# Earlier splits of the down weights, a block plan in two parts, and later routing weights in a Flamingo-style layer

### Which function is being tuned?

```python
x = x + tanh(g_xattn[0]) * gated_mlp_by_token_id(layernorm(x))
x = x + tanh(g_ffn[0])   * ternary_int8_mlp(layernorm(x))
x = x + tanh(g_xattn[1]) * int8_cross_attention(layernorm(x), ctx)
x = x + tanh(g_ffn[1])   * moe_block(layernorm(x))

def moe_block(hidden_states):                       # B=4, S=256, H=256, NH=16, E=16, I=176
    x = rmsnorm(hidden_states, ln1_w)
    ...                                             # causal attention, 16 heads of 128
    hid = hidden_states + attn_out
    x2 = rmsnorm(hid, ln2_w).reshape(-1, h)
    probs = softmax(x2 @ gate_w.T)
    top_w, top_i = top_k(probs, 4)
    top_w = top_w / sum(top_w)
    gu = einsum('th,eih->tei', x2, w1)
    act = silu(gu[..., :I]) * gu[..., I:]
    down = einsum('tei,ehi->teh', act, w2)
    routed = einsum('te,teh->th', wfull, down)
    shared = silu(sg) * su @ sh_down_w.T
    return hid + routed + shared
```

### Which lines change?

Seven down-weight slots instead of three are split by the end of the attention stage (steps 58 to 62, 64 and 65, against 66 to 68), and none in the first shared units. Slots 7 to 17 are split among the routed blocks, against 9 to 17. The gate and up pieces are split every 5/3 steps instead of every second. The value pieces of the last batch are made in steps 47 to 54 instead of every second step from 46 to 60, which also lets the down weights be loaded from step 54 on. The table for the plan is built in step 56, in another place of memory. The plan is cut in two functions, read in units 6 and 7, and its result in unit 8 instead of 7. The routing weights of the last batch are made three units before the end. On GpSimd the row halves and the residuals of the last batch come between the routed blocks, and the first four low halves of the down weights come before the scatter of the third batch.

```diff
--- before.py
+++ after.py
@@ -112,7 +112,7 @@
             return arm[0:HALF, dn_at + 2 * D * s:dn_at + 2 * D * s + 2 * D]
 
 
-        DN_EARLY, DN_IN_D, DN_FIRST = 7, 3, 9
+        DN_EARLY, DN_IN_D, DN_FIRST = 7, 7, 7
 
         def dn_rows(s):
 
@@ -141,7 +141,7 @@
         actE = arm[:, 2976:3328].rearrange("p (r n) -> p r n", r=2)
         aT = arm[0:HALF, 3328:3840].bitcast(fp16).rearrange("p (r l n) -> p r l n", r=2, l=2)
         hot = arm[:, 6912:7680].rearrange("p (j e) -> p j e", e=E1)
-        tri16 = arm[:, 7680:7936].rearrange("p (a b) -> p a b", a=E1)
+        tri16 = front[:, 2048:2304].rearrange("p (a b) -> p a b", a=E1)
         plan = arm[:, 7936:8208].rearrange("p (a b) -> p a b", b=E1)
         dplan = arm[:, 8208:8304].rearrange("p (a b) -> p a b", a=2)
         vvp = arm[:, 8304:8336].rearrange("p (a b) -> p a b", a=2)
@@ -166,9 +166,9 @@
         SPLIT_AT = {0: ("v", 2), 1: ("v", 3), 2: ("q", 1), 3: ("q", 2), 4: ("q", 3),
                     5: ("o", 0), 7: ("o", 1), 9: ("o", 2), 11: ("o", 3)}
         for n in range(CH):
-            SPLIT_AT[14 + 2 * n] = ("gu", n)
+            SPLIT_AT[14 + 5 * n // 3] = ("gu", n)
         for s in range(DN_IN_D):
-            SPLIT_AT[B * NH + 2 + s] = ("dn", s)
+            SPLIT_AT[B * NH - 6 + s + (s >= 5)] = ("dn", s)
         SPLIT = {key: n for n, key in enumerate(ORDER)}
 
         def raw_piece(kind, n):
@@ -366,7 +366,8 @@
             if i == 0:
                 return [(kind, 0, u) for kind in "TV" for u in range(TB)]
 
-            todo = [("V", c, u) for c in range(B) for u in range(NV) if i == NH * c + 2 * u - 2]
+            todo = [("V", c, u) for c in range(B) for u in range(NV)
+                    if i == (NH * c + 2 * u - 2 if c < B - 1 else NH * c - 1 + u)]
             if b + 1 < B and h in (11, 13):
                 todo.append(("T", b + 1, (h - 11) // 2))
             return todo
@@ -379,8 +380,8 @@
 
         STEPS = B * NH + 5
 
-        LATE_AT = {2: [("X", B - 1, 0), ("X", B - 1, 1)], 3: [("G", B - 1, 0)], 5: [("R", B - 1, 0), ("N", 0, 0)],
-                   7: [("Q", 0, 0)]}
+        LATE_AT = {2: [("X", B - 1, 0), ("X", B - 1, 1)], 3: [("G", B - 1, 0)], 5: [("R", B - 1, 0)],
+                   6: [("N", 0, 0)], 8: [("Q", 0, 0)]}
         LATE = [key for n in sorted(LATE_AT) for key in LATE_AT[n]]
         VO_ORDER = vo_plan()
 
@@ -624,11 +625,10 @@
                 hi, lo = (xT2[:, l, :, P * t:P * t + P] for l in range(2))
                 nc.gpsimd.tensor_tensor(lo, full, hi, ALU.subtract).then_inc(e_pool_side, 1)
 
-            def residual(b):
-
-                for t in range(TB * b, TB * b + TB):
-                    pool.wait_ge(e_act_side, ACT_SIDE["hs", t])
-                    nc.gpsimd.tensor_tensor(xs[:, t, :], xs[:, t, :], hid[:, t, :], ALU.add).then_inc(e_pool_side, 1)
+            def residual(t):
+
+                pool.wait_ge(e_act_side, ACT_SIDE["hs", t])
+                nc.gpsimd.tensor_tensor(xs[:, t, :], xs[:, t, :], hid[:, t, :], ALU.add).then_inc(e_pool_side, 1)
 
             def dn_lo(s):
 
@@ -671,20 +671,21 @@
                     if k == JOB["E", TB * b + TB - 1]:
                         for u in range(TB):
                             x_lo(TB * b + u)
-                        residual(b)
+                        for u in range(TB):
+                            residual(TB * b + u)
+                        if b == B - 2:
+                            for s in range(4):
+                                dn_lo(s)
                         scatter_rows(b)
                 if k == JOB["E", TB * (B - 2) + TB - 1]:
-                    for s in range(DN_IN_D):
+                    for s in range(4, DN_IN_D):
                         dn_lo(s)
-            for s in range(DN_IN_D, 7):
-                dn_lo(s)
             scatter_rows(B - 1)
-            for s in range(7, DN_FIRST):
-                dn_lo(s)
-            for u in range(TB):
-                x_lo(TB * (B - 1) + u)
-            residual(B - 1)
             for r in range(BLOCKS):
+                if r in (4, 6):
+                    x_lo(TB * (B - 1) + r // 2 - 2)
+                if r in (8, 10):
+                    residual(TB * (B - 1) + r // 2 - 4)
                 pool.wait_ge(e_yr, r + 1)
                 nc.gpsimd.indirect_dma_start(
                     ytab, bass.IndirectOffsetOnAxis(ap=dstI[:, r:r + 1], axis=0), yb[:, r % XB, :],
@@ -1114,7 +1115,12 @@
                 step(V.tensor_scalar(tiles, tiles, MAGIC, None, ALU.add))
                 step(V.tensor_scalar(tiles, tiles, MAGIC, 1.0, ALU.subtract, ALU.max))
                 step(V.tensor_tensor(plan[:, 0:E1, :], tri16, tiles[:, None, :].broadcast_to([P, E1, E1]), ALU.mult))
-                step(V.tensor_reduce(ends, plan[:, 0:E1, :], AX.X, ALU.add))
+                run(V.tensor_reduce(ends, plan[:, 0:E1, :], AX.X, ALU.add))
+
+            def e_columns():
+
+                tiles, ends, after = plan[:, E1, :], vvp[:, 0, :], vvp[:, 1, :]
+                settle()
                 step(V.tensor_scalar(after, ends, jcol[:, 0:1], None, ALU.is_le))
                 run(V.tensor_reduce(pcol[:, 0:1], after, AX.X, ALU.add))
                 step(V.tensor_tensor_reduce(out=junk[:, :], in0=after, in1=tiles, scale=1.0, scalar=0.0,
@@ -1330,6 +1336,9 @@
                     d_qk_lo(i)
                 if i == 6:
                     ln_diagonals()
+                if i == G - 8:
+                    run(V.tensor_tensor(tri16, iota16[:, :, None].broadcast_to([P, E1, E1]),
+                                        iota16[:, None, :].broadcast_to([P, E1, E1]), ALU.is_ge))
                 for key in vo_step(i, True):
                     vo_read(key)
                 if 1 <= i <= G:
@@ -1409,13 +1418,15 @@
                     t = T - TB + u
                     if n in (0, 1):
                         (e_square, e_scale)[n](t)
-                if n == 1:
-                    run(V.tensor_tensor(tri16, iota16[:, :, None].broadcast_to([P, E1, E1]),
-                                        iota16[:, None, :].broadcast_to([P, E1, E1]), ALU.is_ge))
-                if n in (4, 8, 9):
-                    {4: e_route, 8: e_weights, 9: e_chosen}[n](B - 1)
+                if n == 4:
+                    e_route(B - 1)
+                if n == UNITS_N - 3:
+                    e_weights(B - 1)
+                    e_chosen(B - 1)
                 for key in LATE_AT.get(n, ()):
                     vo_read(key)
+                if n == 7:
+                    e_columns()
                 if 3 <= n and UNITS[n - 3][0] == "S" and UNITS[n - 3][2] == 1:
                     shared_out(n - 3)
                 if n + 2 < UNITS_N and UNITS[n + 2][0] == "R":
@@ -1763,8 +1774,6 @@
                     expert_out(n - 3)
                 if n + 2 < UNITS_N and UNITS[n + 2][0] == "R":
                     expert_x_hi(UNITS[n + 2][1])
-                if n < DN_FIRST - DN_IN_D:
-                    split_hi("dn", DN_IN_D + n)
                 if 2 * HEAD + 1 <= n < 2 * HEAD + 1 + EX - DN_FIRST:
                     split_hi("dn", DN_FIRST + n - 2 * HEAD - 1)
                 if n < UNITS_N:
```

### What does the profiler show before the change?

One profiled execution on the slowest core, in us unless ns is written; L12 is line 12 of the kernel. 1 busy time (PEld: TensorE's weight loads), 2 busy tenths in 40 slices (PEclk: granted clock), 3 DMA queues, 4 the chain that ended last, 5 costly groups with the idle time before them and its releaser, 6 DMA issues. The chain is left out here.

```text
span 795.5 us, 15926 instructions
## 1 busy us (share of the span) xinstructions
PE 645.0 (81%) x4873; PEld 500.4 (63%) x4873; DVE 628.7 (79%) x2137; ACT 446.8 (56%) x1107; POOL 175.6 (22%) x218
## 2 busy tenths in 40 slices
PE   4788246888887866789999899989999677999990
PEld 3555123666676753558877777878787455677770
DVE  6668579999997784868788888787878587988866
ACT  1832126878777852546555555646565534855652
POOL 4432401111000010000001041103013451444445
PEclk9979657999999985989999999999999888999995
DMA  9601199800300053000010020112113321344445
GB/s 330 228 25 41 59 313 351 256 7 9 114 7 8 1 212 106 28 1 1 25 31 27 28 84 28 28 35 77 36 33 107 107 86 31 125 131 132 132 160 184
DMA packets 50159, 74.04 MB, mean 93 GB/s; under 512 B 5213, under 2 KB 42045, under 8 KB 48925
## 3 DMA queue, kind: packets, MB, share of 16 engines
q1 hardware_dynamic: 43644, 59.09, 23.4%
q0 software_dynamic: 4560, 12.72, 4.5%
q10 hardware_dynamic: 1872, 1.21, 0.5%
HBM read 39.44 MB, written 33.56 MB: 92 GB/s over the span
## 5 line engine op out<-in xcount | busy, mean ns | idle before, releaser
L657 POOL TENSOR_TENSOR rstd<-powin,nhalf 128x1 f32<-128x1 f32 x51 | 36.6, 723 | 352.5 <-DVE powin L723 283.4
L2076 PE MATMUL bank<-arm 128*128 128x256 f16 x768 | 98.7, 280 | 2.3 <-DVE arm L1136 2.3
L1454 ACT COPY arm<-bank 128x512 f32<-128x512 f32 (+5 forms) x135 | 70.8, 565 | 44.2 <-PE bank L1840 30.9
L2076 PEld LDWEIGHTS bank<-arm 128*128 128x128 f16 x768 | 77.1, 100 | 20.5 <-issue 3.8
L1704 ACT ACTIVATE armW<-bank 128x512 f16<-128x512 f32 x64 | 38.2, 598 | 82.8 <-PE bank L2076 82.8
L2302 PE MATMUL bank<-arm 128*128 (+1 forms) x378 | 69.6, 322 | 1.1 <-issue 0.4
L1530 ACT ACTIVATE arm<-arm,nmC 128x256 f32<-128x256 f32 x128 | 57.2, 506 | 10.9 <-DVE nmC L988 10.1
L1980 PE MATMUL bank<-arm 128*68 128x128 f32 x512 | 61.7, 274 | 0.6 <-ACT arm L1454 0.6
L689 POOL DMA_INDIRECT ytab<-arm x47 | 45.2, 963 | 69.7 <-ACT arm L1758 69.7
L1980 PEld LDWEIGHTS bank<-arm 128*68 128x68 f32 x512 | 57.9, 141 | 2.5 <-issue 1.2
L2236 PE MATMUL bank<-arm 128*128 128x256 f16 x384 | 52.8, 275 | 3.3 <-issue 2.9
(11 more groups left out here) (299 smaller groups left out, 1610.3 us busy)
## 6 DMA issues: line engine op xcount, KB each, us to landing
xtab<-hid SPq DMA_DIRECT2D x3, 5848.0 KB, 36.3
arm<-in_w_moe SPq DMA_DIRECT2D x25, 256.0 KB, 2.6
arm<-xtab SPq DMA_DIRECT2D x47, 136.0 KB, 2.1
arm<-ytab SPq DMA_DIRECT2D x3, 1024.0 KB, 6.7
arm<-in_kwT SPq DMA_DIRECT2D x1, 2048.0 KB, 8.9
arm<-in_qwT SPq DMA_DIRECT2D x1, 2048.0 KB, 7.8
arm<-in_vwT SPq DMA_DIRECT2D x1, 2048.0 KB, 7.9
arm<-in_owT SPq DMA_DIRECT2D x1, 1536.0 KB, 6.6
```

The costliest lines, as they stand in the source:

```text
L1454: A.copy(dst, src).then_inc(s, 1)
L2076: last = M(bank[g % 2][:, S * k:S * k + S], split_piece(kind, q)[:, w_, 512 * i + HD * at:512 * i + HD * at + HD], xT2[:, x_, i, S * b:S * ...
```

### What were the times without the change?

| | before |
|---|---|
| median of three runs | 793.75 us (792.02 to 794.83) |
| profiled execution, its own time | 797.26 us |
| its span | 795.5 us |
| PE busy | 645.0 us (81%) |
| DVE busy | 628.7 us (79%) |
| ACT busy | 446.8 us (56%) |
| POOL busy | 175.6 us (22%) |
| first matmuls of the shared units | at 623.66 us |
| first matmuls of a routed block | at 662.06 us |

### What was predicted before the run?

The prediction took the hand-over from attention to experts to be bounded by waits between engines, not TensorE. Gains of 9.5 us less 3.5 us given back made 6 us: 787.8 us, range 782.0 to 793.5 us.

### Did it help?

New time over old: 0.9849, so faster.

The changed kernel takes 781.86 us (median of four runs, 779.84 to 785.28) against 793.62 us (792.02 to 794.83) for the kernel before: 11.8 us less, a ratio of 0.9849 with a 95% interval of 0.9829 to 0.987. The profiled execution has a span of 779.5 us against 795.5 us.

A forecast was written before the change was run, and what follows sets the result against it.

The forecast's parts named there:

- a hold of VectorE: Before the first routed block: moving routing weights and GpSimd work ends TensorE's wait on a 4.82 us VectorE operation; 4.5 us gained.
- the plan in two parts: In the hand-over to the experts: cutting VectorE's ranking and planning shortens TensorE's 3.85 us wait; 2 us gained.
- an earlier scatter: Ahead of the last scatter: the 1.37 us table and the slot splits leave the norm chain's way; 3 us gained.
- The earlier splits and their price: In the last heads: four more slots cost ScalarE about 5 us and GpSimd disturbs VectorE; about 2.5 us given back.
- The price among the blocks: Among the routed blocks: two more slots, the row work and weights ahead of the final sums; about 1 us given back.
- The pieces that were called neutral: In the attention stage: moving the value pieces was claimed to be neutral.
- The way to a loss that was named: Down-weight loads land after step 58, ScalarE stalls, heads lose 8 us or more: about 797 us; slower by over 0.3%: chance 0.12.

### Why the gain came out twice as large as predicted

The prediction was 787.8 us with a range of 782.0 to 793.5 us: 6 us less, as 4.5 us for a hold of VectorE, 2 us for the plan in two parts and 3 us for an earlier scatter, with 2.5 and 1 us given back. The measured time is 781.86 us, 11.8 us less and just below the range. The direction, the place and the waits of TensorE were right. What the sum left out is the clock that those waits cost.

**The main cause.** The change removes most of two waits of TensorE in the hand-over from attention to experts, each with VectorE at its head. One was 4.80 us long: VectorE sat 4.82 us on a 128x32 operation of the routing weights, beside GpSimd tensor operations. Making those weights near the end, with nothing else changed, took 5.2 us off the kernel before (788.88 us, ratio 0.9934). The other was 3.85 us long, while VectorE ranked the rows and made the block plan in one go. Putting the plan back into one piece added 4.2 us to the changed kernel (786.06 us; 5.7 us by the ratios) and brought back a wait of 3.85 us. One of the two was measured on the kernel before and the other on the changed one, so their sum, 9.4 us beside 11.8 us, shows their size and is no exact split.

**The step that failed: only waits were added up, and the clock behind them was put at nothing.** In the stretch from the first shared unit to the first transpose of a block the prediction took 9.5 us off. The two traces have 8.9 us less waiting there (14.15 us before, 5.23 us after), and place by place the waits agree with the terms. At the start of the stretch, ahead of the scatter, 1.71 and 3.36 us became 0.86 and 1.18 us: 3.0 us, where 3 were counted; 1.3 us of it came without the splits, since with them back in their old places and the rest as changed the two waits are 1.71 and 2.08 us. At the plan 3.85 us became 0.67, 0.85 and 0.53 us: 1.8 us, where 2 were counted. At the hold 4.80 us became 0.96 us: 3.8 us, where 4.5 were counted. But the same matmuls also took 4.4 us less (23.82 us busy before, 19.42 us after). Behind its waits the kernel before ran many of them at the lower level, 1.2 of 2.4 GHz: six matmuls of 128x352 took 1.97 us instead of 1.06 us, and the mean granted clock of the stretch was 0.78 against 1.00. No term of the prediction holds these 4.4 us, and they are most of the 5.8 us by which it fell short. The rest lies outside the stretch, where 3.5 us were to be given back: by the traces 2.3 us were, and from head 5 to head 46 the changed kernel is 1.9 us shorter.

The single runs say the same. With the plan in one piece again the stretch is 4.0 us longer: 1.6 us are waits and 2.4 us the clock, at 0.88. With the seven down-weight slots back in their old places it is 6.0 us longer: 1.2 us are waits and 4.8 us the clock, at 0.83. With the routing weights alone moved, the waits of the stretch fall by 4.3 us, and the matmuls of the next 33 us, which had run at 0.94 behind the hold, are 1.9 us shorter at 1.00. How much the clock gives in one execution varies: with GpSimd's row work put back ahead of the blocks, the waits at the start are the same as in the changed kernel, and yet the clock fell to 0.93 and cost 1.4 us. Over the whole execution the mean granted clock was 0.931 to 0.937 in the four runs of the changed kernel; in the kernel before it was 0.920 to 0.928 in fifteen runs on one chip and 0.910 to 0.934 in sixteen on another.

**The hold.** Its mechanism is narrower than the prediction let it seem. With the weights moved, the other VectorE operations that met the same GpSimd work took their normal 0.34 and 0.42 us; they have one source in a PSUM bank, and the held one has both in SBUF. The Trainium skill, "SBUF — State Buffer", section "Who interferes with whom", says that a VectorE instruction with two SBUF inputs contends with a GpSimd instruction that reads SBUF, and one with at most one SBUF input, outside the two-port modes, does not. By that rule the hold would go as it did, and the traces agree with it. The rival, that the chain of the weights was slow by itself, is excluded: with only the faster pace of the pieces, the value pieces and the seven early splits put into the kernel before (the attention half of the change), the same operation stood in the same unit, GpSimd's tensor work came at another time, and it took 0.18 us.

**The earlier splits and their price.** With the seven down-weight slots split in the last heads, the first scatter row of the last batch comes 14.5 us after the first shared unit, against 20.5 us with the splits back in their old places and the rest as changed. The heads pay 2.4 us for these 6.0 us, where 2.5 were counted, the way out of the stage 0.9 us and the blocks 0.9 us. By the run, undoing the splits moved the median only from 781.86 to 782.37 us, with room for some 3 us either way. So the part of the change that looks like its core is worth little once the two waits are gone.

**The price among the blocks was too small, and a gain hid it.** 1 us was counted for the slots and rows there and the late weights. From the first transpose of a block to unit 24 the changed kernel takes 0.9 us more than the one before, which looks right. But with the routing weights alone moved that part takes 32.9 us, against 34.9 us before and 35.8 us in the changed kernel. So 2.9 us were paid, and 2.0 us came from the clock behind the hold. Most of the price is the rows. With them back ahead of the blocks the part takes 33.5 us, and in the changed kernel each of the four row operations holds a small VectorE operation with two SBUF sources (0.59 to 0.78 us instead of 0.16 us). That kernel took 780.52 us, within the noise of the changed one: the rows could have stayed where they were.

**The pieces that were called neutral.** From head 5 to head 46 the changed kernel is 1.9 us shorter, and with the down-weight splits back, heads 46 to 63 are 2.0 us shorter than before. The faster pace of the gate and up pieces alone gave a ratio of 0.999 (0.9967 to 1.0014). Whether these pieces are worth one or two microseconds stays open; the runs exclude that this pace alone carries the result.

**Why the parts do not add.** The attention half alone brought the kernel before to 785.8 us, although it leaves the weights in unit 8: their first operations then ran beside descriptor work of GpSimd, and the one that had been held took 0.18 us. The changed kernel with the splits put back reached 782.37 us. Both remove the same hold, and it can be gained only once. The way to a loss that was named, a late load of the down weights that stalls ScalarE and the heads, did not come: heads 46 to 63 took 74.5 us against 74.2 us.

### What carries over to other kernels?

When TensorE waits several microseconds for another engine in a hand-over, price the wait and then the matmuls behind it, at both levels of the clock. Here the clock gave back half as much as the waits did, and for single parts of the change more than the waits did. Then look at what the other engine did in one go ahead of the operation waited for, and cut it so that the operation in demand comes between. A VectorE operation that takes many times its usual duration beside GpSimd tensor work is a matter of where its sources lie: move it, or give it a source in PSUM (no run here tried that), before moving the GpSimd work. Work of GpSimd that is spread out can meet such an operation each time, as the four row operations did. When two parts of a change can each remove the same wait, test each from both ends, alone on the old kernel and taken out of the new one.

### What did the runs show of the hardware?

The hold can outlast one GpSimd instruction. The 128x32 operation, 0.18 us elsewhere, ended at 657.33 us, 0.1 us after the start of the last of six tensor operations that followed one another from 653.07 us on; it did not get in between the first five. The kernel with only the faster pace of the gate and up pieces has the same hold of 4.82 us. It is not always so long: with the attention half of the change alone, a 128x128 operation with both sources in SBUF took 0.47 us, 0.28 us elsewhere, beside two residuals that took 1.45 us together. With the splits back, a 128x16 operation with both sources in SBUF took 1.11 us beside the second of two, and it and its accumulator read ended with it (timeline of that kernel):

```profile
645.54 2.27 POOL L637 TENSOR_TENSOR arm<-arm 88x512 f16<-88x512 f32 x2
```

```profile
646.75 1.11 DVE L1370 CUSTOM_DVE_ANT_0 junk<-arm 128x16 f32<-128x16 f32 x1
647.79 0.07 DVE L1370 DVE_READ_ACCUMULATOR2_ANT arm<- 128x1 f32 x1
```

Equal code got different clocks. Behind the same wait of 2.95 us between heads 4 and 5, the kernel before ran its matmuls at the lower level and the changed one did not. Timeline and windows, before:

```profile
342.30 1.44 PE L2236 MATMUL bank<-arm 128*128 128x256 f16 x6 [2.95 <-issue]
```

```profile
340.00:345.00 5.00, 2.70 (x10) 1.46 (x11) 2.63 (x6) 1.32 (x2) 0.00 (x0) 0.64 0.00 0
345.00:350.00 5.00, 5.00 (x31) 3.45 (x29) 1.42 (x5) 1.03 (x2) 0.00 (x0) 0.68 0.00 0
```

After:

```profile
341.97 0.82 PE L2245 MATMUL bank<-arm 128*128 128x256 f16 x6 [2.94 <-issue]
```

```profile
340.00:345.00 5.00, 3.03 (x22) 2.17 (x23) 3.05 (x6) 0.99 (x2) 0.00 (x0) 1.00 0.00 0
345.00:350.00 5.00, 5.00 (x50) 4.61 (x48) 3.22 (x13) 2.98 (x9) 0.00 (x0) 1.00 0.00 0
```

From head 4 to head 5 the eight traces take 8.1 to 8.2 us five times and 10.3 to 11.0 us three times, whatever the kernel. A single pair of traces can so differ by 2.9 us in code that the change does not touch, and stages should be compared from a mark behind such a place.
